# Reordering one turn of a software pipeline, and unread matmuls in TensorE's waits

**Profile.** How to read it: one execution, slowest core, us unless ns; L and a number is a source line. 1 busy time by engine, 2 the same in 40 slices (tenths; PEclk the granted TensorE clock), 3 DMA queues, 4 the chain that set the end, 5 groups by cost and what they waited for, 6 DMA issues and landing times.

```text
span 753.7 us, 17661 instructions
## 1 busy us (share of the span) xinstructions
PE 652.2 (87%) x4392; PEld 385.5 (51%) x4392; DVE 628.6 (83%) x2592; ACT 394.8 (52%) x873; POOL 330.4 (44%) x379
## 2 busy tenths in 40 slices
PE   1674995677999999999999999999999999999975
PEld 0553663344555555555555555555555555555432
DVE  5998888778889888888888888888888888888763
ACT  6963993022555555555555555555555555555553
POOL 2000006622355555555555555555555555555464
PEclk9999995699999999999999999999999999999988
DMA  7100000103443444434444444444444444442333
GB/s 231 57 0 1 0 0 1 35 29 85 114 93 93 91 91 91 91 91 91 91 91 92 91 91 92 104 98 99 102 98 99 98 98 106 97 96 66 64 66 77
DMA packets 61292, 60.37 MB, mean 80 GB/s; under 512 B 21796, under 2 KB 56724, under 8 KB 60756
## 3 DMA queue, kind: packets, MB, share of 16 engines
q1 hardware_dynamic: 58836, 59.34, 34.5%
q10 hardware_dynamic: 2240, 0.73, 0.4%
q0 software_dynamic: 192, 0.01, 0.0%
HBM read 55.18 MB, written 4.89 MB: 80 GB/s over the span
## 4 chain that ended last, share of the span: by engine, by line
PE 45%; DMA 15%; DVE 15%; issue 10%; POOL 7%; ACT 5%; POOLq 0%; ACTq 0%; DVEq 0%; SPq 0%
PE bank L1310 16%; PE bank L1415 7%; DMA skill_rows<-w_d 6%; DMA feat_parts<-w_d 6%; DVE feat_parts L932 5%; PE bank L1405 4%; PE bank L1406 4%; PE bank L1322 3%; DMA w_d<-wT 3%; POOL feat_parts L439 2%; ACT skill_rows L580 2%; PE bank L1173 2%; PE bank L1211 2%; PE bank L1222 1%; PE bank L1202 1%
## 5 line engine op out<-in xcount | busy, mean ns | idle before, releaser
L580 ACT ACTIVATE skill_rows<-bank,b1T,w_scale 128x512 f32<-128x512 f32 x256 | 198.0, 777 | 80.1 <-PE bank L1406 76.9
L1310 PE MATMUL bank<-feat_parts 128*128 128x256 f32 (+3 forms) x512 | 163.2, 444 | 15.0 <-DVE feat_parts L932 13.1
L1415 PE MATMUL bank<-skill_rows,w_sb 128*64 128x256 f32 x1024 | 122.5, 382 | 0.0
L1310 PEld LDWEIGHTS bank<-feat_parts 128*128 128x128 f32 x512 | 90.1, 192 | 60.6 <-issue 19.1
L418 POOL TENSOR_TENSOR t_z<-t_z,power 128x4 f32<-128x4 f32 x32 | 32.5, 1017 | 176.3 <-DVE t_z L979 176.3
L553 ACT ACTIVATE feat_parts<-bank 128x384 f32<-128x384 f32 (+2 forms) x96 | 36.5, 380 | 114.9 <-DVE feat_parts L938 114.2
L1415 PEld LDWEIGHTS bank<-skill_rows,w_sb 128*64 128x64 f32 x1024 | 71.2, 138 | 35.8 <-ACT skill_rows L580 2.7
L439 POOL TENSOR_TENSOR feat_parts<-skill_rows 128x512 f32<-128x512 f32 x64 | 81.4, 1271 | 13.9 <-DVE skill_rows L1067 13.9
L932 DVE TENSOR_TENSOR_SCAN feat_parts<-same,feat_parts 128x512 f32<-128x512 f32 x62 | 86.9, 1441 | 0.0
L424 POOL TENSOR_TENSOR h_scale<-t_h,power 128x4 f32<-128x4 f32 x32 | 32.4, 1012 | 98.0 <-DVE t_h L1010 98.0
L1067 DVE SCALAR_TENSOR_TENSOR skill_rows<-bank,b2T,feat_parts 128x256 f32<-128x256 f32 x128 | 52.9, 472 | 12.4 <-PE bank L1415 12.4
(11 more groups left out here) (259 smaller groups left out, 1233.7 us busy)
## 6 DMA issues: line engine op xcount, KB each, us to landing
skill_rows<-w_d SPq DMA_DIRECT2D x32, 512.0 KB, 6.2
feat_parts<-w_d SPq DMA_DIRECT2D x32, 512.0 KB, 6.2
same<-factor_d SPq DMA_DIRECT2D x31, 512.0 KB, 3.9
skill_rows<-skill_row_d SPq DMA_DIRECT2D x4, 1024.0 KB, 7.8
out<-o_sb SPq DMA_DIRECT2D x32, 128.0 KB, 5.9
w_sb<-in_L_ffn_W ACTq DMA_DIRECT2D x2, 256.0 KB
w_d<-wT SPq DMA_DIRECT2D x32, 16.0 KB, 1.4
table_k<-table_d SPq DMA_DIRECT2D x9, 2.5 KB
```

The source lines that it names most:

```text
L580: act.activation(hid[:, e, :], h_bank[e % 2][:, :], ACT.Gelu, bias=b1T[:, e:e + 1], scale=w1_scale[:, e:e + 1]).then_inc(ac_gelu, 1)
L1310: last = pe.matmul(n_bank[sc % 2][:, 0:WIDE[sc]], xs[:, k, sc * P:(sc + 1) * P], xs[:, k, sc * P:S], start=(k == 0), stop=(k == NK - 1))
L1415: last = pe.matmul(z_bank[q % 2][n * D:(n + 1) * D, at:at + S // 2], w2_sb[:, e, :], hid[:, e, n * (S // 2):(n + 1) * (S // 2)], start=Tru ...
```

**Old kernel.**

| | before |
|---|---|
| median of 3 (us) | 755.88 |
| lowest to highest (us) | 755.05 to 760.0 |
| the profiled execution's own time (us) | 755.61 |
| its span (us) | 753.7 |
| TensorE matmul busy (us) | 652.2 (87%) |
| VectorE busy (us) | 628.6 (83%) |
| ScalarE busy (us) | 394.8 (52%) |
| GpSimd busy (us) | 330.4 (44%) |
| busy in 200 to 400 us: TensorE, VectorE (us) | 191.74, 175.64 |
| mean granted clock of TensorE | 0.97 |

**Computes.**

```python
# attention, a scan over the 512 steps; x_state and rho are carried
x_update = relu(v_prev @ Dx.T)
x_t = 0.97 * x_state + x_update
x_t = x_t / max(sum(abs(x_t)), 1e-12)
a_star = einsum('bdn,bn->bd', rho, x_t)
y_core = ln(a_star) @ Dy.T
y_t = relu(y_core) * relu(x_t)
v_star = ln(y_t @ E.T)
rho_t = 0.97 * rho + ln(v_prev)[:, :, None] * x_t[:, None, :]
...
# experts, on xn = ln(h) * gamma + beta
top_vals, top_idx = top_k(xn @ Wr + br, 2); w = softmax(top_vals)
for e in range(8):
    y = y + (gelu(xn @ W1[e] + b1[e]) @ W2[e] + b2[e]) * w_full[..., e, None]
return h + y
```

**Change tried.** On TensorE the pre-activation of the next sequence (`update`) is issued ahead of `fold`. On VectorE the relu products leave `scan` and become `scan_input`; the first comes ahead of the output addition (`finish`), the second behind it. A function `keep_running` issues matmuls whose results nobody reads, into banks that are overwritten later, at ten places of the head, of turns 0 to 2, of turn `B` and ahead of the last `fold`.

```diff
+            def scan_input(b, k):
+
+                if k == 0:
+                    dve.wait_ge(ld_factor, 16 * b)
+                dve.wait_ge(pe_pre, NK * b + k + 1)
+                dve.scalar_tensor_tensor(relu_b[:, k, :], n_bank[k][:, :], 0.0, factor[:, 1, :], ALU.max, ALU.mult)\
+                   .then_inc(dv_relu, 1)
+
             def scan(b):
 
-                dve.wait_ge(ld_factor, 16 * b)
                 wait(dve, pe_s, C * b)
                 wait(dve, dv_y, 2 * NK * b)
-                for k in range(NK):
-                    dve.wait_ge(pe_pre, NK * b + k + 1)
-                    dve.scalar_tensor_tensor(relu_b[:, k, :], n_bank[k][:, :], 0.0, factor[:, 1, :], ALU.max, ALU.mult)\
-                       .then_inc(dv_relu, 1)
                 for k in range(NK):
...
+                if ahead:
+                    scan_input(i + 1, 0)
                 if done:
                     finish(i - 4)
                 if ahead:
+                    scan_input(i + 1, 1)
                     scan(i + 1)
...
+            def keep_running(n, idle_bank):
+
+                for _ in range(n):
+                    pe.matmul(idle_bank[:, :], table_k[:, D:D + P], feat_k[:, 0:S], start=True, stop=True)
+
+            keep_running(14, bank[1])
             pe.wait_ge(upd_in, 1)
...
                 pe.wait_ge(first_set, 1)
+                keep_running(28, bank[7])
                 pe.wait_ge(factors_in, 1)
...
+                filling = isinstance(i, int) and i < 3
+                if filling:
+                    keep_running(3, bank[2])
                 if att:
                     values(i)
+                if filling:
+                    keep_running(2, bank[2])
...
                 if rt:
+                    if isinstance(i, int) and i == B:
+                        keep_running(8, n_bank[0])
                     weights_T(t)
...
-                if done:
-                    fold(i - 4)
+                if filling and i < 2:
+                    keep_running(4, bank[2])
                 if isinstance(i, int) and i == 2:
                     expert_parts_T()
                 if ahead:
                     update(i + 1)
+                if done:
+                    if isinstance(i, int) and i == B:
+                        keep_running(4, n_bank[0])
+                    fold(i - 4)
...
+                if filling:
+                    keep_running(2, bank[6] if i == 2 else bank[2])
                 if att:
                     z_rows(i)
...
             expert_T()
+            keep_running(8, bank[2])
             turn(0, True, False, False, False, False, True, 0)
...
             turn(B + 2, False, False, False, True, True, False, 0)
+            keep_running(12, n_bank[0])
             fold(B - 1)
```

**Outcome.** Change in run time: -1.1%.

The changed kernel took 748.75 us (median of 4, 748.53 to 749.38) against 755.78 us before in the same runs; the ratio is 0.9888 with a 95% interval of 0.9856 to 0.992. The profiled executions had spans of 753.7 us before and 746.5 us after, 7.2 us apart.

What follows compares the result with a forecast made beforehand. TensorE was taken to bound the repeated turns, losing two waits per turn. From 755.9 us, less 9 (turns), 1.5 (head) and 2 (tail), plus 1 (turns 0 to 2), came 744.4; predicted 744.5 us, range 738.5 to 751.5.

Steps and rivals of the forecast that it cites:

- The reordered turn: Repeated turns: with the pre-activation first, VectorE's scans end about 0.4 us earlier; 0.3 us for each of 29 turns, 9 us.
- The fold's wait: TensorE's wait for GpSimd's sum, about 0.33 us per turn: does not vanish, its idle time moves to the transposes.
- The head: Before the first scores: unread matmuls raise the clock, net 1 to 2 us gained; those in turns 0 to 2 cost 1.
- The tail: End of the kernel, where the clock was 0.5 from 718 to 726 us: at full clock it gives 2 us.
- The rival: Head clock stays at half, 28 matmuls end 7 us late, delayed addition holds transposes: 762 us; slower by over 1%, 0.04.

**Why the prediction was right in its time and wrong in its terms.**

The prediction gave 744.5 us, 738.5 to 751.5, and faster by over 1% as the likeliest case. The time was 748.75 us, a ratio of 0.9888. The main cause of the measured gain is the clock of TensorE in the head (up to turn 3) and in the tail (from turn 31 on): with the unread matmuls the granted clock was 0.88 instead of 0.50 in 120 to 140 us and 1.00 instead of 0.72 in 716 to 728 us, and 4.4 of the 7.2 us between the profiled spans lie there. The new order gave the other 2.8 us, 0.10 us for each of 28 turns. With the matmuls alone these turns took 506.6 us, as before (506.3), and with both parts, in two executions, 503.4 and 503.5 us.

These shares hold for the traced executions, and the part of the clock is not steady. A second trace of the changed kernel had a span of 748.9 us: there the turns gave 3.0 us and the head and tail only 1.8 us. In the series of the later runs most executions of the kernel before took 759 to 761 us, and none of them was traced. Against their median of 759.99 us the order alone (755.42 us) gained 4.6 us and the matmuls alone (752.88 us) gained 7.1 us, each more than its share above. Where that surplus lies stays open.

**The reordered turn, 9 us forecast, 2.8 us measured.** This is the step that failed. The prediction had the two scans on VectorE, for which the next turn's first score product waits, start and so also end about 0.4 us earlier, and counted 0.3 us per turn. They did start 0.59 us earlier (counted from the turn's `y_core`), but they ended 0.11 us earlier. The scans have two inputs in SBUF, and so has GpSimd's 128x512 addition of two experts' parts, which stands in the program behind its own short operations and is not ordered against the scans. Moved forward, the scans fell onto it in full: the addition took 2.25 us instead of 1.27, and the second scan 2.23 us instead of 1.2. The pair took 3.37 us instead of 2.89. With that addition held back until the scans were done the pair took 2.33 us, the turn 17.64 us instead of 17.98, and the kernel 740.6 us. The prediction read the scans' 2.89 us before as their own duration; 0.56 us of it was already such a block, since the first of the pair took 1.77 us and the second 1.19. With the same addition held back in the kernel before, the turn fell from 18.08 to 17.60 us and the kernel took 742.1 us, with the old order. So the wait ahead of the score product was a wait for GpSimd and not a matter of the order: once it is gone, the new order (17.64 us) gives nothing over the old one (17.60).

The Trainium skill, page "SBUF — State Buffer", section "Who interferes with whom", says that a VectorE instruction with two SBUF inputs contends with a GpSimd instruction that reads SBUF. The same page of the Trainium skill, section "Summary: rules for kernel authors", says that the one of the two that issues second is blocked until the first finishes. The traces agree in the main: the addition that came second took 0.98 us more (2.25 less 1.27), most of the 1.2 us of the first scan, and the second scan behind it in turn took 1.0 us more (2.23 less 1.2). The section "Who interferes with whom" of the Trainium skill's page "SBUF — State Buffer" also says that a VectorE instruction with at most one SBUF input, outside the perf modes that use two ports, does not contend with GpSimd. That agrees too: with the addition held back it ran beside VectorE's products of one PSUM and one SBUF input, and these took 475 ns on the mean of the whole run, against 472 ns before.

**The fold's wait.** Before, TensorE waited 0.33 us in each repeated turn ahead of `fold`, for GpSimd's sum. The prediction said that this idle time would move to the transposes of the next rows and not vanish. That was so: 0.40 us stand there, behind GpSimd's low part, and the fold's waits fell from 29 to 3. Another 0.2 us per turn, ahead of the pre-activation, was not foreseen.

**The head, 1.5 us gained less 1 us for turns 0 to 2.** Measured together: 2.7 us up to turn 3 in the first trace, 1.8 us in the repeated one, 1.1 us with the matmuls alone. The sign was right and the term too small. The prediction had the 28 matmuls ahead of the first factor product overrun their wait by 1 to 3 us; the first factor product in fact started 0.17 us earlier than before. Since the clock was up, the small products ahead of them took 1.94 us instead of 3.57, and that made the room. The matmuls of turns 0 to 2 cost 0.9 us (28.33 us from turn 0 to turn 2 with them, 27.40 us without), close to the 1 us said. Without them the clock fell in turn 2 and that turn took 2.4 us longer; a fall in turn 2 or 3 shows in two of the four traces without them and in none of the four with them, so that they keep the clock up there is likely and not shown.

**The tail, 2 us.** In the first trace it was 1.35 us from turn 31 to the last fold and 0.3 us behind it. In the repeated one the part up to the last fold took 57.6 us, where it took 57.3 us before, so the gain of the tail depends on the execution: of five traces with the matmuls of the tail, three show 56.0 us and two 57.6 us.

**The rival.** The prediction's way to a slower kernel had the clock stay at half through the head, the 28 matmuls last 12 us and the delayed output addition hold the transposes back: 762 us. The clock was back at 1.00 in 122 to 126 us, and the 28 matmuls took some 8 us. Its other half, the held-back transposes, came true with 0.4 us per turn of wait, in place of the fold's wait and not on top of it.

The errors had opposite signs: for the turns 9 us were forecast and 2.8 measured, for the parts with the clock 2.5 us were forecast (1.5 and 2 gained, 1 lost) and 4.4 measured. That the time lay in the range is owed in part to this, and so to luck.

**What to carry to other kernels.**

Before work is moved forward on VectorE, look at what GpSimd runs in the place where it will land, and compare an instruction's duration there with the shortest one of the same shape: here a scan of 1.77 us beside one of 1.19 us was a block, and it counts as busy time in the profile. One wait that put a GpSimd addition behind two scans was worth 14 us of span in the old order and 9 us in the new one, with turns of nearly the same length in the end, where the reordering gave 2.8 us. Unread matmuls that hold TensorE's clock are worth what runs at the lower level on the path, here 1.8 to 4.4 us of span, and should be judged by several executions, since the place where the clock falls moves.

**What the runs showed of the hardware.**

- Two scans that follow each other on VectorE do not keep GpSimd out: the addition that waited, 2.25 us long instead of 1.27, came in between them, and the second scan then took 2.23 us instead of 1.2. Both engines lost a microsecond.
- TensorE's clock fell in different places in executions of the same or nearly the same kernel: in turn 3 with the order alone (0.66 in 186 to 190 us), in turn 2 without the early matmuls (0.50 in 178 to 182 us), in the tail of the repeated kernel (0.74 in 716 to 720 us) and not in that of its first trace (1.00). The Trainium skill, page "TensorE: Matmul & The Clock Gate", section "What's actually happening", says that the number of matmuls that one kernel runs at the lower clock as it starts differs from run to run. The head of the changed kernel agrees: its first unread matmuls, of which each trace holds 13, took 4.38 us in one execution and 5.47 us in the other.
- The kernel before took 755.1 to 761.3 us in all its executions, and the changed one 748.5 to 750.9 us. What the executions near 760 us lost was not traced and stays open.
